# The stage between two graph layers spread over the first layer's tail, and its tables made by quarters

## What was changed

The stage between the layers no longer has a block of its own. It is cut into four groups of 1024 targets; the steps of groups 0 to 2 (turn, statistics, normalise, turn back, multiply by W) are issued between the rest gathers and the leftovers of the tail of the first layer's loop, and group 3 follows the last leftover. To find room, `wh` shares its memory with the buffers `adjs`. The source rows of the first 1024 nodes are computed and stored in the tail too. The tables lose their own block as well and stand ahead of the sweeps in the same block: VectorE now makes both weighted products (one was GpSimd's), ScalarE writes the third piece (VectorE's before), ScalarE's copies of the source rows stand between the quarters, the mean's matmuls wait for the third quarter, and the sweeps' buffers reuse the tables' memory by quarters. The sweeps themselves are unchanged.

```diff
+                    def root(gr):
+                        r = slice(gr * G8, (gr + 1) * G8)
+                        act.wait_ge(var2_ready, 2 * gr + 1)
+                        nc.scalar.activation(rstd[:, r], rstd[:, r], ACT.Sqrt).then_inc(sqrt2_done, 1)
+
+                    def normal(gr):
+                        act.wait_ge(var2_ready, 2 * gr + 2)
+                        if gr >= 2:
+                            act.wait_ge(h2t_ps, 2 * (gr - 1))
+                        for k in range(1 if gr == LASTG else 2):
+                            for b in range(GB * k, GB * (k + 1)):
+                                c = gr * G8 + b
+                                last = nc.scalar.activation(h2[:, gr % 2, b, :], xs[:, c, :], ACT.Relu,
+                                                            bias=mean_rstd[:, c:c + 1], scale=rstd[:, c:c + 1])
+                            last.then_inc(h2_by_act, 1)
+
+                    def turned(gr):
+                        for k in range(1 if gr == LASTG else 2):
+                            g = 2 * gr + k
+                            act.wait_ge(h2t_ps, g + 1)
+                            nc.scalar.activation(h2t[:, g * GW:(g + 1) * GW], banks[2 + k], ACT.Relu).then_inc(h2t_by_act, 1)
+
+                    def values(gr):
+                        for n in range(3):
+                            if gr == LASTG and n == 1:
+                                continue
+                            act.wait_ge(wh_ps, 3 * gr + n + 1)
+                            copy_wh(nc.scalar.copy, gr, n).then_inc(wh_by_act, 1)
...
+                    root(0)
+                    normal(0)
+                    turned(0)
+                    root(1)
+                    normal(1)
+                    values(0)
+                    source_rows()
+                    turned(1)
+                    root(2)
+                    normal(2)
+                    values(1)
+                    turned(2)
+                    root(LASTG)
+                    normal(LASTG)
+                    values(2)
+                    turned(LASTG)
+                    values(LASTG)
...
+                    def turn(gr):
+                        if gr < LASTG:
+                            pe.wait_ge(maxed, 8 * NU)
+                            pe.wait_ge(rest_maxed, 2 * (NU - NWIN))
+                            pe.wait_ge(slot_free, NU - NWIN)
+                        else:
+                            pe.wait_ge(rest_maxed, 2 * NU)
+                            pe.wait_ge(slot_free, NU)
+                        for k in range(2):
+                            g = 2 * gr + k
+                            if gr > 0:
+                                pe.wait_ge(x1_done, g - 1)
+                            for j in range(GB):
+                                b = GB * g + j
+                                last = nc.tensor.transpose(banks[k][:, j * P:(j + 1) * P], acc[:, b * P:(b + 1) * P], ident[:])
+                            last.then_inc(x1_ps, 1)
+
...
                                 make_rest_code(t - 1, s + 6)
+                            if t == NU and s == 1:
+                                turn(0)
                             if j > 0:
                                 gather_rest(t - 2 + half, 1 - half, j - 1)
                             if j == 1:
@@ -421,6 +577,31 @@
                                 fetch_first(t - LATE, min(8 * (t + 1) + 4 * (half + 1), 8 * NU))
                             if j == 3:
                                 fetch_more(t - LATE, half)
+                            if t == NU and s == 0:
+                                pe.wait_ge(ident_built, 1)
+                                pe.wait_ge(w_in, 16)
+                                pe.wait_ge(maxed, 8 * NU)
+                                nc.tensor.transpose(banks[3][:, 0:P], w_ext[:, 0:F], ident[:]).then_inc(wt_ps, 1)
+                            if t == NU and s == 4:
+                                pe.wait_ge(wt_sb, 1)
+                                pe.wait_ge(a_in, 16 * 2 * H)
+                                nc.tensor.matmul(banks[2][:, 0:2 * H], wt[:], a_diag[:], start=True, stop=True).then_inc(wa_ps, 1)
+                                turn(1)
+                            if t == NU + 1 and s == 3:
+                                normal(0)
+                                turn(2)
+                            if t == NU + 2 and s == 3:
+                                values(0)
+                                source_rows()
+                            if t == NU + 2 and s == 4:
+                                normal(1)
+                            if t == NU + 2 and s == 7:
+                                values(1)
+                    turn(LASTG)
+                    normal(2)
+                    values(2)
+                    normal(LASTG)
+                    values(LASTG)
...
+                    def turn(gr):
+                        for g in range(2 * gr, 2 * gr + 2):
+                            vec.wait_ge(x1_ps, g + 1)
+                            view = xs[:, GB * g:GB * (g + 1), :]
+                            nc.vector.scalar_tensor_tensor(view, banks[g % 2].rearrange("p (b f) -> p b f", f=F),
+                                                           1.0 / SCALE, view, ALU.mult, ALU.add).then_inc(x1_done, 1)
+
+                    def spread_of(gr):
+                        for b in range(gr * G8, (gr + 1) * G8):
+                            vec.wait_ge(x1_done, b // GB + 1)
+                            nc.vector.bn_stats(stats[:, b, :], xs[:, b, :]).then_inc(stats_ready, 1)
+
+                    def factors(gr):
+                        r = slice(gr * G8, (gr + 1) * G8)
+                        for b in range(gr * G8, (gr + 1) * G8):
+                            vec.wait_ge(stats_ready, b + 1)
+                            last = nc.vector.bn_aggr(mv[:, b, :], stats[:, b, :])
+                        link2(last)
+                        nc.vector.tensor_scalar(rstd[:, r], mv[:, r, 1], EPS, None, ALU.add).then_inc(var2_ready, 1)
+                        link2(nc.vector.tensor_scalar(vareps[:, r], mv[:, r, 1], EPS, -0.5, ALU.add, ALU.mult))
+                        vec.wait_ge(sqrt2_done, gr + 1)
+                        link2(nc.vector.reciprocal(rstd[:, r], rstd[:, r]))
+                        link2(nc.vector.tensor_tensor(vareps[:, r], vareps[:, r], rstd[:, r], ALU.mult))
+                        link2(nc.vector.tensor_tensor(vareps[:, r], vareps[:, r], rstd[:, r], ALU.mult))
+                        link2(nc.vector.scalar_tensor_tensor(rstd[:, r], vareps[:, r], 1.5, rstd[:, r], ALU.add, ALU.mult))
+                        nc.vector.scalar_tensor_tensor(mean_rstd[:, r], mv[:, r, 0], -1.0, rstd[:, r], ALU.mult, ALU.mult
+                                                       ).then_inc(var2_ready, 1)
+
...
+                            if t == NU and s == 3:
+                                turn(0)
+                                spread_of(0)
+                            if t == NU and s == 7:
+                                for k in range(3):
+                                    count(LASTB, k)
+                                factors(0)
+                            if t == NU + 1 and s == 0:
+                                for k in range(3, 9):
+                                    count(LASTB, k)
+                                turn(1)
+                                spread_of(1)
+                            if t == NU + 2 and s == 2:
+                                factors(1)
+                                turn(2)
+                            if t == NU + 2 and s == 4:
+                                spread_of(2)
+                            if t == NU + 3 and s == 6:
+                                factors(2)
+                    turn(LASTG)
+                    spread_of(LASTG)
+                    factors(LASTG)
+                    normal(LASTG)
+                    vec.wait_ge(wt_sb, 1)
+                    link2(nc.vector.tensor_tensor(wsq[:], wt[:], wt[:], ALU.mult))
+                    link2(nc.vector.tensor_reduce(test[:, 2:3], wsq[:], AX.X, ALU.add))
+                    link2(nc.vector.tensor_scalar(lmax[:, 2 * H:2 * H + 1], test[:, 2:3], LARGEST / NORM, None, ALU.mult))
+                    last_values()
...
+        def sweep_buffer(i, q, dt):
+            return quarter_flat(i, q)[:, 0:IW].bitcast(dt).rearrange("p (k i) -> p k i", k=2)
+
+        def table(n):
+            return work[:, 2 * NQ * QF + n * P:2 * NQ * QF + (n + 1) * P]
+
+        bexp, dexp, z0 = (table(n).rearrange("p (c h) -> p c h", c=NC) for n in range(3))
+        ones = table(3)
+        exps = (bexp, dexp)
+        step = [sweep_buffer(1, q, BF16) for q in range(3)]
+        hmat = [sweep_buffer(1, 3, F16)] + [sweep_buffer(0, q, F16) for q in range(3)]
...
+                pe.wait_ge(s_sb, NG - 2)
+                pe.wait_ge(ones_ready, 1)
+                pe.wait_ge(clamped, NQ - 1)
```

(198 more changed lines are left out.)

388 lines of the change are left out of this document (87 added, 301 removed).

## What the kernel has to compute

```python
def reference(x, adj, W, a):
    h = maximum(layernorm(x), 0)
    x = x + where(has_nbr, max over j with adj[i, j] of h[j], 0)
    h = maximum(layernorm(x), 0)
    Wh = (h @ W).reshape(4096, 4, 32)
    e = leaky_relu(s_src[:, None] + s_dst[None], 0.2)    # s_src, s_dst = Wh . a, by head
    attention = softmax(where(adj, e, -9e15), axis=1)
    return x + elu(attention @ Wh)
```

## The kernel as it stood

| | |
|---|---|
| time, median of 3 runs | 1235.91 us (1235.09 to 1237.94) |
| profiled execution, its time | 1238.25 us |
| profiled execution, span of the core | 1236.7 us |
| PE / DVE / ACT / POOL busy | 1128.5 / 1122.6 / 850.5 / 66.0 us |
| granted TensorE clock, mean | 0.966 |

### Profiler output for the unedited kernel

How to read it: one execution, slowest core, us unless ns; L and a number is a source line. 1 busy time by engine, 2 the same in 40 slices (tenths; PEclk the granted TensorE clock), 3 DMA queues, 4 the chain that set the end, 5 groups by cost and what they waited for, 6 DMA issues and landing times. The chain is left out here.

```text
span 1236.7 us, 25046 instructions
## 1 busy us (share of the span) xinstructions
PE 1128.5 (91%) x9291; PEld 730.8 (59%) x9291; DVE 1122.6 (91%) x1533; ACT 850.5 (69%) x1102; POOL 66.0 (5%) x59
## 2 busy tenths in 40 slices
PE   3999999999999999999999565599999999999994
PEld 0344444443444443444444163599999999999994
DVE  6899999998999998899999377999999999999995
ACT  4766666564666664566653045799999999999992
POOL 3940000000000000000000004000000000000000
PEclk9999999999999999999999877699999999999997
DMA  8654554443554543445420006103321340232000
GB/s 272 224 185 138 171 171 141 167 139 119 186 167 144 171 142 115 156 144 178 138 87 1 2 1 287 56 2 104 138 104 52 138 171 19 104 137 104 19 2 19
DMA packets 39174, 148.91 MB, mean 120 GB/s; under 512 B 8820, under 2 KB 13556, under 8 KB 32884
## 3 DMA queue, kind: packets, MB, share of 16 engines
q1 hardware_dynamic: 39032, 147.02, 34.6%
HBM read 111.22 MB, written 35.72 MB: 119 GB/s over the span
## 5 line engine op out<-in xcount | busy, mean ns | idle before, releaser
L1131 PE MATMUL psum<-vals,hmat 128*128 128x165 f16 x4096 | 423.4, 237 | 30.5 <-DVE hmat L1208 23.8
L1131 PEld LDWEIGHTS psum<-vals,hmat 128*128 128x128 f16 x4096 | 315.5, 97 | 36.5 <-issue 30.6
L562 DVE TENSOR_TENSOR acc<-psum,acc 128x1024 f32<-128x1024 f32 x256 | 312.9, 1222 | 23.1 <-PE psum L321 12.5
L321 PE MATMUL psum<-pick,hparts 128*128 128x512 f16 x1024 | 268.8, 386 | 0.1
L352 PE MATMUL psum<-rest_pick,hparts 128*128 128x512 f16 x1024 | 251.3, 379 | 4.6 <-DVE acc L571 4.6
L250 ACT CAST code<-psum 128x512 f16<-128x512 f32 x256 | 150.3, 587 | 145.1 <-PE psum L306 144.9
L258 ACT CAST rest_code<-psum 128x512 f16<-128x512 f32 x256 | 151.5, 592 | 125.2 <-PE psum L340 125.2
L1134 PE MATMUL psum<-acc,mask 128*128 128x132 f16 x1024 | 210.2, 220 | 0.0
L1134 PE MATMUL psum<-plus,mask 128*128 128x132 f16 x1024 | 209.1, 220 | 0.0
L321 PEld LDWEIGHTS psum<-pick,hparts 128*128 128x128 f16 x1024 | 100.8, 99 | 125.9 <-issue 11.9
L352 PEld LDWEIGHTS psum<-rest_pick,hparts 128*128 128x128 f16 x1024 | 99.6, 98 | 120.9 <-issue 6.7
(11 more groups left out here) (148 smaller groups left out, 1012.1 us busy)
## 6 DMA issues: line engine op xcount, KB each, us to landing
adjs<-in_adj_t SPq DMA_DIRECT2D x128, 512.0 KB, 3.9
mask_t_dram<-mask_t SPq DMA_DIRECT2D x32, 1024.0 KB, 6.8
mask<-mask_t_dram SPq DMA_DIRECT2D x16, 2048.0 KB, 8.3
srow<-s_dram SPq DMA_DIRECT2D x4, 1024.0 KB, 5.6
wh<-s_dram SPq DMA_DIRECT2D x4, 1024.0 KB, 10.6
out_x<-acc SPq DMA_DIRECT2D x4, 512.0 KB, 3.3
last_row<-rest_code SPq DMA_DIRECT2D x64, 1.0 KB, 2.4
xs<-in_x SPq DMA_DIRECT2D x1, 256.0 KB, 3.0
```

The costliest lines, as they stand in the source:

```text
L321: last = nc.tensor.matmul(near_ps[s % 2][:, side * GW:(side + 1) * GW], hparts[:, WIN * window(u) + q, k, :], pick[half][r][:, q % 2, side ...
L562: nc.vector.tensor_tensor(acc_of(u), near_ps[s % 2], acc_of(u), ALU.max).then_inc(maxed, 1)
L1131: nc.tensor.matmul(banks[b][:, k * CH:(k + 1) * CH], m[:, k, b * P:(b + 1) * P], vals[:, c, 2 * a + k, :], start=(c == 0 and k == 0), stop ...
```

## A guess before measuring

A chain of hand-offs, no engine, was taken to bound the kernel where the change acts. Stage 19 us saved less 5 lost in the tail, tables 6, clock 1: 21 off 1235.9, so 1215 us, range 1205 to 1226.

## On the chip

The edit saved 1.8% of the run time.

The changed kernel takes 1214.11 us (median of 4 runs, 1212.85 to 1215.89) against 1235.94 us before: a ratio of 0.9824 with a 95% interval of 0.9812 to 0.9837, or 21.8 us less. The prediction was 1215 us.

The account below looks back on a forecast made before the run.

Parts of the forecast that it names:

- The stage: Between the layers: three of four groups move into the tail, 16 us left of 35.3, 19 saved.
- The tail: End of the first layer's loop: transposes waiting for ScalarE stand ahead of the last leftover's gather, 5 us lost.
- the clock: Tail and first sweep: a busier TensorE may hold its clock better, 1 us gained.
- The tables: Ahead of the sweeps: VectorE loses waits and slow instructions, takes over GpSimd's products, gives clamps to ScalarE; net 6 us saved.
- slow steps: In the tables: VectorE instructions that ran beside GpSimd, 2.47 us against 0.71; some 5 us over three of them.
- The strongest way to a slower kernel: Tail and tables: new waits run one after another, the stage's 35.3 us only change place; about 1240 us, slower 0.03.

## Looking back

### Why the prediction came out right

The main cause of the 21.8 us: the steps of three of the four groups of the stage between the layers now run in idle time of the first layer's tail. The stage behind the last leftover fell from 35.3 to 16.75 us. With the same steps in the same order put behind the tail it took 35.5 us again, and the kernel 1229.90 us in place of 1214.11. The second cause are the tables, 38.2 to 29.7 us; with the old tables put back behind the new stage the kernel took 1220.53 us, 6.4 us more than the changed one. That is less than the tables' share, since a wait of GpSimd at the start of the kernel went with it (the last of the terms below).

Term by term:

- **The stage** was predicted to fall from 35.3 us to 16 us. It fell to 16.75. The estimate was a quarter of the old time, 9 us, for the last group, plus 7 us for hand-offs, the reduction and the test that don't shrink; the 7 us were not read from a row, and they came out within 1 us. The rival that the gain lies in finer groups is ruled out by the run with the groups behind the tail.
- **The tail** was predicted to grow by 5 us, with some 1 us for the clock in the tail and the first sweep given back: 4 us net. It grew by less, and the clock was the term that was too small. From the last unit's last maximum to the end of the last leftover the tail took 35.45 us before and 36.45 us after. With the groups put behind it, it took 33.6 us, so the net price lies between 1.0 and 2.9 us; one profile of each kernel fixes it no better. In that run the two leftover gathers took 2.45 and 3.60 us, in the changed kernel 1.90 and 1.89, so 2.3 us of the price were paid by the clock: the groups' transposes and matmuls kept TensorE busy, and the granted clock stayed at 1.00 from 690 to 710 us where it had averaged 0.99 and 0.50 with the groups behind the tail, and 0.90 and 0.67 before. That it was the clock is shown by the kernel before with filler matmuls in its tail: gathers of 1.90 us, a tail of 32.4 us and 3.4 us off the time. At that same clock of 1.00 the groups cost 4.1 us, near the predicted 5; against before the clock gave 3.1 us of them back, where 1 was predicted. The Trainium skill, "TensorE: Matmul & The Clock Gate", section "What's actually happening", has the two levels, 1.2 GHz for an idle and 2.4 GHz for a busy array; the gathers of 3.60 and 1.90 us agree with that.
- **The tables** were predicted to lose 6 us. They lost 8.5. The parts named add up to more than the 6 us that were put down: a wait of 4.4 us that went, 5 us of slow steps that went, 3 us of clamps moved to ScalarE, 5 us of products taken on: 7.4 us less. The prediction gives no reason for the rest; if it was an allowance for hand-offs by quarter, VectorE's line shows none of them (9.93 us busy of the 10 from 740 us on). Besides, the wait of 0.53 us for the end of the tables' block went too, which was named but not priced.
- **That the slow steps came from GpSimd beside VectorE** had a rival, the mask transfers that ran at the same time. The changed kernel rules it out: from 740 to 750 us the DMA engines are busy all the time (share 1.01, 434 GB/s) with GpSimd idle, and the same steps take 1.26 and 0.71 us; beside GpSimd's products they took up to 2.90 and 2.47 us, with the old tables put back as well. The Trainium skill, "SBUF — State Buffer", section "Who interferes with whom", says that a VectorE instruction with two SBUF inputs, or one in a mode that uses both ports, contends for a shared port pair with a GpSimd instruction that reads SBUF, and that one blocks the other, while transfers contend with neither; these durations agree.
- **The start of the kernel** was not in the prediction at all. A wait of about 10 us stands ahead of the first GpSimd instruction, other than a memset, that follows the reduction over all partitions. Before, that was the first of GpSimd's products in the tables. Since the products have left the tables it is the first select of the next execution: a wait of 10.85 us, and TensorE's first matmul comes 5.8 us later. Part of that is caught up in the first layer. With one extra GpSimd instruction in the tables the wait moved back there, the first matmul came at 7.66 us, the tail began 3.2 us earlier, and the kernel took 1211.84 us: about 2 to 3 us of the change's gain are lost here. That the wait is the load of another library of instructions is the likely reading, not a shown one.

So the mechanism held, and that the total came out within 1 us of the forecast is in part luck, because the misses cancel: the tail with its clock 1 to 3 us better than predicted, the tables 2.5 us better, the start 2 to 3 us worse, and the executions scatter by some 3 us. By the parts of the two profiled executions the sum is +2.1 (first layer with start and tail) - 18.6 - 8.5 - 0.4 = -25.4 us, where the medians say -21.8 us. Part of that gap is seen in the first layer: the profiled execution of before was a long one, its tail began at 675.3 us, and in the three other kernels without the wait at the start it began at 672.5 to 674.2. The rest is open.

The strongest way to a slower kernel, that all waits in the tail run one after the other, did not come about: VectorE was busy 8.21 and 6.77 us of 10 there, and the tail grew by 1.0 us. The clock did hold better at the first sweep, 1.00 in its first 10 us where it was 0.53, but that was worth nothing that can be seen: the sweeps take 452.5 us before and 452.1 us after.

### What to carry to other kernels

A stage of hand-offs between two busy phases is worth cutting into groups only if the groups can go where engines idle: cut alone, the stage took 35.5 us against 35.3; with three groups in the tail's idle time it took 16.75. Price the last group as its share of the old time plus every hand-off that does not shrink, and count the clock as a credit when the moved work fills gaps of TensorE on the path. When an engine's work is taken out of a late stage, look at what that engine does first in the next execution.

### What the runs showed of the hardware

In all six traces GpSimd waits 9.38 to 10.85 us ahead of its first instruction, other than a memset, that follows the reduction over all partitions, in the same execution or in the next. The trace shows it only as idle time put down to "issue", and where it falls depends on what GpSimd did last in the execution before: the kernel before paid 9.77 us in its tables and 0.29 us at its start, the changed one 10.85 us at its start. The Trainium skill, "GPSIMD Engine Reference", section 2.1 "Instruction dispatch", has about 6 us for the first call of a freshly loaded kernel, with no instruction for it in the profile. If this wait is that load, it is about 10 us here, and the measurement decides.

Filler matmuls made a kernel faster: with 36 that nothing reads in its tail the kernel before took 3.4 us less than its 1236.29.
